# A four-layer conditioned network on one core: modulation rows in column tiles, tokens loaded first, the recurrence's condition made at feed-forward's end

## The diff under test

In `project_to_heads` the tokens are loaded ahead of the modulation weights and the bias behind them, each with a semaphore of its own. The condition is repeated over 32 columns, so that the four batches' products go to four column tiles of one PSUM bank. VectorE adds the bias once per 512 columns for all batches (and the 1 of `1 + scale`), a row-tiled matmul with a row of ones spreads each batch's row over 128 partitions, and ScalarE copies it out. In `feed_forward`, PE makes the recurrence's condition after the second product, and VectorE splits it between the steps of the last half. In `attend` the order of the weight parts is another. In `gru` the states lie contiguous and a separate two-slot buffer holds the factors of the scan, at the price of one VectorE write in each step. In `shared_and_routed` the router's rows are made later.

```diff
--- project_to_heads
-        cond_rep = sb("cond_rep", [P, 2, B, P])
+        ROWS = P // B
+        cond_rep = sb("cond_rep", [P, 2, B, ROWS])
+        ada_rows = sb("ada_rows", [P, 6 * D])
+        first_row = sb("first_row", [P, P])
...
-                sp.dma_start(W_ada[:], ...).then_inc(cond_in, 16)
-                sp.dma_start(X[:], ...).then_inc(loads, 16)
+                sp.dma_start(X[:], ...).then_inc(x_in, 16)
+                sp.dma_start(W_ada[:], ...).then_inc(w_ada_in, 16)
+                sp.dma_start(bias_ada[:], ...).then_inc(bias_in, 16)
                 sp.dma_start(Wqkv[:], ...).then_inc(loads, 16)
...
                 for n in range(3):
+                    for k in range(2):
+                        for b in range(B):
+                            mm = pe.matmul(PS[b * ROWS:b * ROWS + ROWS, n, :], cond_rep[:, k, b, :], W_ada[:, k, n * 512:(n + 1) * 512], ...)
+                    mm.then_inc(ada_mm, 1)
+                for n in range(3):
+                    pe.wait_ge(ada_added, (1, 3, 3)[n])
+                    if n == 2:
+                        pe.wait_ge(ada_done, B)
                     for b in range(B):
-                        for k in range(2):
-                            mm = pe.matmul(PS[:, ada_bank(n, b), :], cond_rep[:, k, b, :], W_ada[:, k, n * 512:(n + 1) * 512], ...)
-                        mm.then_inc(ada_mm, 1)
+                        rows = slice(b * ROWS, b * ROWS + ROWS)
+                        pe.matmul(PS[:, ada_bank(n, b), :], first_row[rows, :], ada_rows[rows, n * 512:(n + 1) * 512], ...).then_inc(ada_spread, 1)
...
-                norm_scalars(act, arrive, rsqrt, cols_done, c)
+                copy_ada(0, 0)
+                copy_ada(0, 1)
+                rsqrt(c(1), c(0), c(20))
+                copy_ada(0, 2)
+                copy_ada(0, 3)
+                arrive()
+                act.activation(c(3), c(2), ACT.Ln, scale=1.0, bias=1.0)
+                act.activation(c(4), c(2), ACT.Ln, scale=-1.0, bias=1.0).then_inc(cols_done, 1)
+                for b in range(B):
+                    copy_ada(1, b)
+                rsqrt(c(6), c(5), c(20))
+                for b in range(B):
+                    copy_ada(2, b)
...
-                for b in range(B):
-                    modulation(0, b)
-                norm_columns(dve, columns, c, BS, MV, lambda n: modulation(1, n))
+                dve.wait_ge(bias_in, 16)
+                for n in range(3):
+                    add_ada_bias(n)
+                norm_columns(dve, columns, c, BS, MV, lambda n: None)
                 dve.wait_ge(ada_done, B)
-                dve.tensor_scalar(ada[:, :, 1, :], ada[:, :, 1, :], 1.0, None, ALU.add).then_inc(cond_ready, 1)
                 modulated(0)
-                for n, b in ((1, 2), (1, 3), (2, 0), (2, 1), (2, 2), (2, 3)):
-                    modulation(n, b)
--- attend, VectorE, by group g
                     if g == 3:
+                        part_w(0)
+                    if g == 5:
+                        part_w(1)
+                    if g == 6:
                         bound_largest()
-                    if g == 5:
+                    if g == 7:
                         find_factors()
-                    if g in (6, 7):
-                        part_u(g - 6)
-                    if 12 <= g < 16:
-                        part_w(g - 12)
+                    if g in (12, 13):
+                        part_w(g - 10)
+                    if g in (14, 15):
+                        part_u(g - 14)
--- feed_forward
                 pe.wait_ge(ff_copied, W)
+                pe.wait_ge(rec.loaded, 48)
+                for n, (a, z) in enumerate(((0, 512), (512, 3 * D))):
+                    for k in range(2):
+                        mm = pe.matmul(PS[0:B, n, 0:z - a], rec.cond[:, k, :], rec.Cv[:, k, a:z], ...)
+                mm.then_inc(v_mm, 1)
...
+                dve.tensor_scalar(rec.bias[:], rec.bias[:], rec.SUMS, None, ALU.mult).then_inc(v_step, 1)
+                dve.memset(rec.V1[:], 0.0)
...
+                dve.tensor_copy(rec.V1[0:B, :], rec.V[:]).then_inc(v_step, 1)
                 clamp_length(HALF, W)
...
+                dve.tensor_tensor(rec.V[:], rec.V[:], rec.V1[0:B, :], ALU.subtract).then_inc(v_step, 1)
                 ask_gained(HALF, W)
+                dve.tensor_copy(rec.VM[:], rec.V[:]).then_inc(v_step, 1)
                 ask_tangent, ask_scale = factors(HALF, W)
                 ask_tangent()
+                dve.tensor_copy(rec.V1[32:32 + B, :], rec.VM[:])
                 ask_scale()
+                dve.tensor_tensor(rec.V1[64:64 + B, :], rec.V[:], rec.VM[:], ALU.subtract)
--- gru
-        HS = sb("states", [P, 8 * CH + 1, 2, B, 3])
+        HS = sb("states", [P, 8 * CH + 1, 2, B])
+        F3 = sb("reset_factors", [P, 2, 2, B, 3])
...
-                        act.activation(HS[:, s, :, :, 2], gate(half, 1)[:, t, :, :], ACT.Sigmoid, ...)
+                        act.activation(F3[:, s % 2, :, :, 2], gate(half, 1)[:, t, :, :], ACT.Sigmoid, ...)
...
                         dve.tensor_tensor(new, ZN[:], KEEP[:], ALU.add).then_inc(h_ready, 1)
+                        dve.tensor_tensor(F3[:, (s + 1) % 2, :, :, 1], ZN[:], KEEP[:], ALU.add)
                         dve.wait_ge(h_ready, at + 1)
                         dve.tensor_tensor(HP[:, 1, :, :], new, HP[:, 0, :, :], ALU.subtract).then_inc(hb_ready, 1)
```

More of the change, by code:

```diff
@@ L399, in project_to_heads @@
         PS = ctx.enter_context(nc.psum_tensor("ps_qkv", [P, 8, 512], F32))
-        loads, cond_in = sem("loads"), sem("cond_in")
-        cond_ready, ada_mm, ada_done = sem("cond_ready"), sem("ada_mm"), sem("ada_done")
+        loads, cond_in, w_ada_in, x_in, bias_in = sem("loads"), sem("cond_in"), sem("w_ada_in"), sem("x_in"), sem("bias_ada_in")
+        cond_ready, ada_mm, ada_added, ada_spread, ada_done = (
+            sem("cond_ready"), sem("ada_mm"), sem("ada_added"), sem("ada_spread"), sem("ada_done"))
         dve_step, act_step, cols_ready, cols_done = sem("dve_step"), sem("act_step"), sem("cols_ready"), sem("cols_done")
+        row_cleared = sem("row_cleared")
         centred, u_ready, u_turned, u_copied, u_ss = sem("centred"), sem("u_ready"), sem("u_turned"), sem("u_copied"), sem("u_ss")
         qkv_mm, qkv_out, qkv_sq, sq_summed = sem("qkv_mm"), sem("qkv_out"), sem("qkv_sq"), sem("sq_summed")
-        LOADS = 16 * 4
+        LOADS = 16 * 2
         flat_qkv = QKV[:].rearrange("p n h d -> p n (h d)")
@@ L419, in ada_bank @@
         def ada_bank(n, b):
-            return 4 + b if n == 1 else b
+            return b if n == 1 else 4 + b
         def turn_bank(i, j):
@@ L435, in _ @@
                 sp.dma_start(cond[:], cond_t.rearrange("(k p) b -> p k b", p=P)).then_inc(cond_in, 16)
-                sp.dma_start(W_ada[:], w_ada.rearrange("(k p) n -> p k n", p=P)).then_inc(cond_in, 16)
-                sp.dma_start(X[:], x.rearrange("b (j p) d -> p (b j) d", p=P)).then_inc(loads, 16)
+                sp.dma_start(X[:], x.rearrange("b (j p) d -> p (b j) d", p=P)).then_inc(x_in, 16)
+                sp.dma_start(W_ada[:], w_ada.rearrange("(k p) n -> p k n", p=P)).then_inc(w_ada_in, 16)
@@ L438, in _ @@
+                sp.dma_start(bias_ada[:], b_ada.rearrange("(a n) -> a n", a=1).broadcast_to([P, 6 * D])).then_inc(bias_in, 16)
                 sp.dma_start(Wqkv[:], w_qkv.rearrange("(k p) n -> p k n", p=P)).then_inc(loads, 16)
-                for dst, src in ((bias_qkv, b_qkv), (bias_ada, b_ada)):
-                    n = src.shape[0]
-                    sp.dma_start(dst[:], src.rearrange("(a n) -> a n", a=1).broadcast_to([P, n])).then_inc(loads, 16)
+                sp.dma_start(bias_qkv[:], b_qkv.rearrange("(a n) -> a n", a=1).broadcast_to([P, 3 * D])).then_inc(loads, 16)
@@ L443, in _ @@
             @block.tensor
             def _(pe):
-                pe.wait_ge(cond_in, 32)
+                pe.wait_ge(w_ada_in, 16)
                 pe.wait_ge(cond_ready, 1)
                 for n in range(3):
-                    for b in range(B):
-                        if n == 2:
-                            pe.wait_ge(ada_done, b + 1)
-                        for k in range(2):
-                            mm = pe.matmul(PS[:, ada_bank(n, b), :], cond_rep[:, k, b, :], W_ada[:, k, n * 512:(n + 1) * 512],
-                                           start=(k == 0), stop=(k == 1))
-                        mm.then_inc(ada_mm, 1)
+                    for k in range(2):
+                        for b in range(B):
+                            mm = pe.matmul(PS[b * ROWS:b * ROWS + ROWS, n, :], cond_rep[:, k, b, :], W_ada[:, k, n * 512:(n + 1) * 512],
+                                           start=(k == 0), stop=(k == 1), skip_group_check=True)
+                    mm.then_inc(ada_mm, 1)
@@ L456, in _ @@
+                for n in range(3):
+                    pe.wait_ge(ada_added, (1, 3, 3)[n])
+                    if n == 2:
+                        pe.wait_ge(ada_done, B)
```

(128 more changed lines are left out.)

15 lines of the change are left out of this document (7 added, 8 removed).

## What the kernel has to compute

```
# layer 0, a hyperbolic transformer block
ada = cond @ w_ada + b_ada                   # (4, 1536): six rows of 256 per batch
xm  = expmap0(layer_norm(logmap0(x)) * (1 + ada[1]) + ada[0])
q, k, v = heads(xm @ w_q + b_q), ...         # attention, then feed-forward with ada[2..5]
# layer 1, a gated recurrence over 512 tokens
v_g = cond @ C_g + b_g                       # for the gates z, r and the candidate
z = sigmoid(x_t W_z + h U_z + v_z);  r = sigmoid(x_t W_r + h U_r + v_r)
h = (1 - z) * h + z * tanh(x_t W + (r * h) U + v_h)
# layer 2, shared and routed experts; layer 3, gated experts
```

## The kernel as it stood

| | |
|---|---|
| median of 3 runs | 2180.52 us (2178.91 to 2181.42) |
| profiled execution: time, span | 2179.31 us, 2177.5 us |
| PE busy | 2031.4 us (93%) |
| VectorE (DVE) busy | 1571.1 us (72%) |
| ScalarE (ACT) busy | 840.7 us (39%) |
| mean granted TensorE clock | 0.735 of full speed |

### Its profile

One profiled execution on the slowest core, in us unless ns is written; L12 is line 12 of the kernel. 1 busy time (PEld: TensorE's weight loads), 2 busy tenths in 40 slices (PEclk: granted clock), 3 DMA queues, 4 the chain that ended last, 5 costly groups with the idle time before them and its releaser, 6 DMA issues. The chain is left out here.

```text
span 2177.5 us, 77128 instructions
## 1 busy us (share of the span) xinstructions
PE 2031.4 (93%) x31893; PEld 1602.4 (74%) x31893; DVE 1571.1 (72%) x8091; ACT 840.7 (39%) x2976; POOL 0.2 (0%) x4
## 2 busy tenths in 40 slices
PE   6799866876999999999999999999899999899998
PEld 3423225764888888888888888888677777678887
DVE  5876576667888888888888888887665555665665
ACT  1477654464333333333333333333222122356664
POOL 0000000000000000000000000000000000000000
PEclk9989978995555555555555555555799999999999
DMA  2000100000000000000000000000100000021320
GB/s 105 31 6 1 40 1 27 1 1 12 13 14 14 9 14 14 9 13 14 9 13 14 14 9 13 4 4 4 40 1 1 1 0 1 2 78 39 116 78 39
DMA packets 25592, 44.55 MB, mean 20 GB/s; under 512 B 4244, under 2 KB 17172, under 8 KB 24984
## 3 DMA queue, kind: packets, MB, share of 16 engines
q1 hardware_dynamic: 25240, 39.62, 5.5%
HBM read 37.52 MB, written 2.10 MB: 18 GB/s over the span
## 5 line engine op out<-in xcount | busy, mean ns | idle before, releaser
L1780 PE MATMUL gate_sums<-x_parts,w_x_parts 128*128 128x64 bf16 x2304 | 271.0, 229 | 0.5 <-DVE x_parts L1875 0.5
L1853 ACT ACTIVATE states<-gate_sums 128x8 f32<-128x8 f32 x512 | 92.7, 181 | 426.7 <-PE gate_sums L1803 426.7
L1803 PE MATMUL gate_sums<-kept_parts,u_parts 128*128 128x4 f16 x6144 | 246.0, 168 | 0.1
L1803 PE MATMUL gate_sums<-state_parts,u_parts 128*128 128x4 f16 x6144 | 245.3, 168 | 0.0
L1803 PEld LDWEIGHTS gate_sums<-kept_parts,u_parts 128*128 128x128 f16 x6144 | 203.6, 105 | 25.0
L1803 PEld LDWEIGHTS gate_sums<-state_parts,u_parts 128*128 128x128 f16 x6144 | 213.9, 105 | 0.0
L1803 PE MATMUL gate_sums<-reset_terms,u_parts 128*128 128x4 f16 x4096 | 191.3, 169 | 3.9 <-DVE reset_terms L1951 1.4
L1803 PE MATMUL gate_sums<-fresh_terms,u_parts 128*128 128x4 f16 x4096 | 191.3, 169 | 1.7 <-DVE fresh_terms L1964 0.9
L1803 PEld LDWEIGHTS gate_sums<-fresh_terms,u_parts 128*128 128x128 f16 x4096 | 148.5, 105 | 48.9 <-DVE fresh_terms L1964 2.0
L1803 PEld LDWEIGHTS gate_sums<-reset_terms,u_parts 128*128 128x128 f16 x4096 | 148.5, 105 | 40.9 <-DVE reset_terms L1951 10.5
L1858 ACT ACTIVATE fresh_factors<-gate_sums 128x8 f32<-128x8 f32 x512 | 92.8, 181 | 210.6 <-PE gate_sums L1803 210.6
(11 more groups left out here) (479 smaller groups left out, 4330.3 us busy)
## 6 DMA issues: line engine op xcount, KB each, us to landing
e_weights_raw<-in_l SPq DMA_DIRECT2D x16, 1024.0 KB, 7.4
next_weights<-in_l SPq DMA_DIRECT2D x28, 256.0 KB, 2.7
x_tokens<-in_x SPq DMA_DIRECT2D x1, 2048.0 KB, 12.2
qkv<-in_l SPq DMA_DIRECT2D x2, 1024.0 KB, 6.8
next_raw<-in_l SPq DMA_DIRECT2D x2, 1024.0 KB, 6.8
out_t<-xt SPq DMA_DIRECT2D x2, 1024.0 KB, 3.9
w_ada_sb<-in_l SPq DMA_DIRECT2D x1, 1536.0 KB, 6.8
xt<-in_l SPq DMA_DIRECT2D x2, 768.0 KB, 6.7
```

Of the source, the lines that this page charges most:

```text
L1780: pe.matmul(gate(half, g)[:, :, m, :], Wx[:, wp, k, w], XP[:, half, xp, k, :].rearrange("p (t b) -> p t b", b=B), start=(m + k + wp + xp = ...
L1803: mm = pe.matmul(out[:, m, :], U[:, u, k, w], columns[:, k, :], start=False, stop=last, skip_group_check=True)
L1853: act.activation(HS[:, s, :, :, 2], gate(half, 1)[:, t, :, :], ACT.Sigmoid, scale=1.0 / SUMS).then_inc(r_ready, 1)
```

## On the chip

Run time stayed within half a per cent, down by 0.46%.

The changed kernel takes 2170.30 us (median of 5 runs, 2169.68 to 2170.76) against 2180.48 us before (5 runs, 2178.91 to 2181.42): a ratio of 0.9954, 95% interval 0.9943 to 0.9964.

What follows compares the result with a forecast made beforehand. The prediction took the head and the recurrence's start to set the gain, the long recurrence being only shifted. 8.5 + 4.5 - 1 = 12 us gave 2168.5 us, range 2160 to 2180.

Steps and rivals of the forecast that it cites:

- 8.5 from the head: Head, normalisation and modulation before attention: the first modulated token starts near 30.5 instead of 38.99, 8.5 us gained.
- 4.5 net from the condition: Recurrence's start and feed-forward's end: 6 us saved at the former, about 1.3 us kept on the latter, net 4.5 us.
- 1 lost: Recurrence: the VectorE write added to each of 512 steps costs 1 us in all.
- Column tiles overlap about four deep, some 5 to 8 us of matmuls: Head, on PE: 24 column-tiled products and twelve row-tiled copies need some 5 to 8 us, even at a cold start's clock.
- First modulated token near 30.5, 8.5 us gained: Head: weights landed near 16.5, bias sums near 22.5, column chain about 8 us behind, then the token; 8.5 us gained.
- That tokens loaded first let the statistics run under the other loads: Head: with the tokens landing first, the 5.33 us of normalisation statistics run while the other loads still arrive.
- About 6 us at the recurrence's start: Start of `gru`: the 3.09 us wait goes and token projections start about 3 us earlier, together 6 us.
- About 1.3 us stays on feed-forward's chain: Feed-forward's end: of VectorE's work splitting the condition, 2.6 us fits idle time and about 1.3 us stays on the chain.
- The later row making in the router: nil within 1 us: Router of the experts' stage: making the rows later changes the time by nothing, within 1 us.
- 0 to 0.02 us for the added write in each step: Recurrence: the added VectorE write costs 0 to 0.02 us a step, as the subtraction waits for the previous result anyway.
- the way to a slower kernel that the forecast named: Recurrence: the write delays the state's low part, 0.05 us times 512 is 25 us, giving 2193; chance of slower 0.09.
- Weight parts in attention in another order: Attention: reordering the weight parts changes the time by nothing, within 1 us.

## Afterwards

### Why the prediction was right in sum, and which steps missed

The main cause: the time fell by 10.2 us (2180.5 to 2170.3), and about half of it is the head, where VectorE's chain of column operations starts at 23.98 us instead of 29.11. Two parts of the change work together there. The layer norm's statistics wait for the tokens alone and not for the last of the loads (they started at 21.35, now at 12.46), and PE's modulation products in four column tiles take 6.97 us instead of 23.49, so that they don't become the next wait. With early statistics and the new load order but full-width products the kernel took 2180.59 us, as before. With the column tiles and early statistics, but the weights loaded ahead of the tokens as before, it took 2169.88 us, as with the whole change. The second large part, 4 us, is the router's rows made later: with those alone put back, the experts' stage was 4.1 us longer.

How the 5 us of the head divide between the two parts is not shown, as the kernel before with nothing but a semaphore of their own for the tokens was not run. Its trace suggests that this alone may be worth most of it. There the tokens had landed near 16.6 (their load was issued at 4.37 and took 12.2 us to land); 5.33 us of statistics, 2.48 us of sums and the 9.88 us of the old chain behind them put the first modulated token near 34.3, an estimate, which is 4.7 us earlier than 38.99. PE's full-width products ended at 34.97 there, ahead of transposes near 36.5.

The forecast was 12 us (8.5 from the head, 4.5 net from the condition, 1 lost), 2168.5 us, and the measured 2170.3 lies in its range. That the sum came so close is luck: the head and the condition together gave some 6 us less than forecast, and the router's rows gave 4 us that the forecast had put at nothing.

- *"Column tiles overlap about four deep, some 5 to 8 us of matmuls": the overlap held, the sum was too small.* The products took 6.97 us and the copies to all partitions 3.2 us, 10.2 in all. The forecast had counted 24 products and 12 copies, but each leaves two matmul records in the trace, 72 in all; the 72 records of the attention's matmuls, from which it took its price, had taken 9.6 us. The Trainium skill, "TensorEngine Tiling (Array Packing)", section Key Properties, says that different tiles run weight loads and matmuls in parallel; the trace agrees, with 48 records of 0.74 us each inside 6.97 us, where the full-width ones, of 0.65 us each, filled 23.49.
- *"First modulated token near 30.5, 8.5 us gained": mis-sized.* It starts at 33.35, 5.64 us earlier than before. The bias sums gave way to the column chain at 23.98, not 22.5. And that chain took 9.37 us, not 8: I had taken two of the old sums off the chain, but those had stood where it waits for ScalarE anyway, about 0.6 us each time. Of the 5.64 us, 4.85 were left at the start of attention; what took the other 0.8 us was not tried.
- *That tokens loaded first let the statistics run under the other loads: true, but the order was worth nothing.* The statistics end at 17.79 and then wait for PE's products; with the weights loaded first and the tokens' own semaphore kept they end at 21.8, and PE's finished products wait for VectorE. Both reach the first modulated token within 0.2 us. What both have over the kernel before is that the statistics don't wait for all loads; there they ended at 26.7.
- *"About 6 us at the recurrence's start": 5.1 us.* The wait for the condition went as said, but the token projections took 4.02 us instead of 2.27, at a granted clock of 0.50 instead of 1.00; PE had been idle for 3.24 us ahead of them, where 4.36 us of condition products had run before. A wait of 0.53 us in the first step, for the next block's tokens, went as well.
- *"About 1.3 us stays on feed-forward's chain": this step failed; it was 3.6 us.* The forecast counted VectorE's operations alone, and those did stay within it: about 0.9 us was lost behind the second half's length, where only they were added. But PE's 2.74 us of condition products went ahead of the first half's transposes; ScalarE copied those out 2.7 us late, its squares stood behind the copies in the same queue, and VectorE idled 3.53 us for them. With the products moved behind those transposes the kernel took 2167.50 us, 2.8 us less. The net gain of the condition's move was thus 1.5 us, not 4.5.
- *"The later row making in the router: nil within 1 us": this step failed; it was 4 us.* I had seen that PE's expert matmuls started without waiting, and did not follow the queue behind them. The rows stood ahead of the router's selection on VectorE, ScalarE's first activations behind that selection, and PE waited 2.39 us for the first hidden part. Over the 9.1 us from the start of that wait the mean granted clock was 0.81, against 1.00 without it; 19% of 9.1 us is 1.7 us, which with the 2.39 comes to the 4.1 us, an estimate.
- *"0 to 0.02 us for the added write in each step": held at its lower end.* From the first to the last of the kept-part weight loads the recurrence takes 1019.1 us before and 1019.4 after; three variants of the changed kernel, all with the write, have 1019.1, 1019.1 and 1018.6, and the kernel before with its loads in the new order, without the write, 1020.3. The subtraction waits for the state's write 0.2 us earlier, and the new write fits between. So the way to a slower kernel that the forecast named, 0.05 us more in each of 512 steps, did not occur.
- *Weight parts in attention in another order, "nil within 1 us": held, at a small loss.* From the start of attention to that of feed-forward the kernels with the new order take 234.1 to 234.4 us (four traces), those with the old one 233.6 (two traces). The order was not tried alone.

### What to carry to other kernels

When two inputs of a step arrive by one queue of loads, find which engine's work ends last behind them: here the order of the loads was worth nothing, while packing products that used a full array for four rows into column tiles, together with letting the statistics start on the tokens alone, was worth 5 us. Work that needs one load should not wait for all of them. Work moved into another engine's idle time has to be followed through every engine that takes part in it: 2.74 us on an idle PE came back as 2.7 us on VectorE, by way of ScalarE's queue. And setup work on a queue costs what stands behind it, not what it does: 3.4 us of making rows that were needed much later starved PE through two other engines.

### What the runs showed of the hardware

The granted clock made two small stages differ from their instruction counts. The 72 token projections of the recurrence's first block took 2.27 us at granted clock 1.00 (2.4 GHz) where 4.4 us of other matmuls ran on PE just ahead of them, and 4.02 us at 0.50 (1.2 GHz) where PE had been idle for 3.2 us: part of what removing those matmuls saves is given back. In the experts' stage the mean granted clock was 0.81 over the 9.1 us from the start of a PE wait of 2.39 us (in the kernel before it was 0.50 from 1560.2 to 1562.2 us, where the wait had ended at 1559.24), where without the wait it stayed at 1.00; the stage lost 4.1 us in all. The Trainium skill, "TensorE: Matmul & The Clock Gate", section What's actually happening, says that the gate follows how busy PE has been recently; both places agree.

An independent 8-column VectorE operation of 0.16 us, put between two others of which the second waits for the first, added nothing that 512 repetitions could show (1019.1 and 1020.3 us without it, 1018.6 to 1019.4 with it).
